# The mixer's gates projected one stage earlier, block by block, and kept in HBM

### What does this kernel compute?

```python
def _mixer(x, w_in, conv_w, w_bc, D_skip, w_out):      # x: normalised rows, width 192
    proj = x @ w_in
    gate, vraw, params = jnp.split(proj, [384, 768], axis=-1)
    conv = <causal depthwise convolution of vraw, 4 taps>
    v = silu(conv)
    bc = (v @ w_bc).reshape(Bsz, T, 6, 2, 8)
    Bm, Cm = _l2norm(bc[..., 0, :]), _l2norm(bc[..., 1, :])
    A, dt = softplus(p[..., 0]), sigmoid(p[..., 1])    # p = params by head
    S = 1.0 / (1.0 + dt * dt * A)
    # scan over tokens, per head, state 8 x 64:
    #   z  = s * (z - d * a * xs + d * B u);  xs = xs + d * z;  y = C xs
    gated = (y + D_skip * u) * silu(gate)
    return gated.reshape(Bsz, T, 384) @ w_out
```

### What was edited?

The projection of the gates and their Silu leave the mixer. In the stage of the step kernels each of the first 112 steps now also does one block of them: two matmuls on TensorE ahead of the turns of that step, one Silu on ScalarE, and one store of 120 x 384 values (184 KB) to `gate_rows` in HBM, issued by ScalarE. The transposed rows `xt` that they need are loaded there, four blocks a load. The mixer loads each block's gates back, two blocks ahead of use, and has one PSUM bank less. The mixer's constants and the scaled weights are loaded ahead of the step kernels' work and stay in SBUF. Semaphores of a stage that has ended are cleared by SyncE and used again. The `sem` helpers of all stages now call `stage_sem`.

```diff
+        self.used, self.spent, self.clear = [], [], []
+
     def constants(self, n):
 
         self.const_before += 16 * n
         return self.const_before
 
     def phase(self):
+
+
+        self.clear, self.spent, self.used = self.clear + self.spent, self.used, []
         return ExitStack()
+
+    def clear_spent(self, eng):
+        for s in self.spent:
+            eng.sem_clear(s)
...
+    def stage_sem(self, name):
+        s = self.clear.pop(0) if self.clear else self.sem(name)
+        self.used.append(s)
+        return s
...
+        self.ident = sp.sb(ctx, "st_ident", [128, 128])
+        self.wg = sp.sb(ctx, "st_wg", [K2, 2, 2 * DI])
+        self.n1 = sp.sb(ctx, "st_n1", [K2, 2])
+        self.wbc = sp.sb(ctx, "st_wbc", [128, 3, EP])
+        self.wout = sp.sb(ctx, "st_wout", [128, 3, D])
+        self.cw = sp.sb(ctx, "st_cw", [128, 3, 4])
+        self.dskip = sp.sb(ctx, "st_dskip", [L, H])
+        self.block_mask = sp.sb(ctx, "st_block_mask", [EP, DI])
+        self.step_mask = sp.sb(ctx, "st_step_mask", [EP, EP])
+        self.head_col = sp.sb(ctx, "st_head_col", [H * NS, H])
+
+
+def step_kernels(nc, sp, c, params, xt, kern_rows, gate_rows, steps):
...
-        ident = sb("ident", [128, 128])
+        ident, wg, n1 = steps.ident, steps.wg, steps.n1
+        xts = sb("xts", [K2, 2, 2, GW])
+        gate = sb("gate", [L, 4, DI])
...
+        b_gate = [sp.ps(ctx, f"kn_gate{i}", [128, 512]) for i in range(2)]
+        s_const, loaded, s_par, s_mem = sp.const, sp.constants(10), sem("par"), sem("mem")
+        s_w, s_gmm, s_gate = sem("w"), sem("gates_mm"), sem("gates")
+        s_xt = [sem("xt0"), sem("xt1")]
+        s_gstore = [sem(f"gates_stored{i}") for i in range(4)]
...
-                eng.dma_start(ident[:, :], c["ident"]).then_inc(s_const, 16)
+                for dst, name in ((ident, "ident"), (n1, "norm1")):
+                    eng.dma_start(dst[:, :], c[name]).then_inc(s_const, 16)
+                eng.dma_start(wg[:, :, :], c["w_in"][:, 0:2 * DI].rearrange("(k p) n -> p k n", p=K2)).then_inc(s_const, 16)
+
+                def load_xt(g):
+                    eng.dma_start(xts[:, g % 2, :, :], xt[:, :, GW * g:GW * g + GW]).then_inc(s_xt[g % 2], 16)
+
+                for g in range(2):
+                    load_xt(g)
+                for dst, name in ((steps.block_mask, "block_mask"), (steps.step_mask, "step_mask"), (steps.head_col, "head_col")):
+                    eng.dma_start(dst[:, :], c[name]).then_inc(s_const, 16)
+                eng.dma_start(steps.cw[:, :, :], c["conv_w"]).then_inc(s_const, 16)
+                eng.dma_start(steps.wbc[:, :, :], c["w_bc"].rearrange("(k p) n -> p k n", p=128)).then_inc(s_const, 16)
+                eng.dma_start(steps.wout[:, :, :], c["w_out"].rearrange("(k p) n -> p k n", p=128)).then_inc(s_const, 16)
+                eng.dma_start(steps.dskip[:, :], c["d_skip"].rearrange("(o h) -> o h", o=1).to_broadcast([L, H])).then_inc(s_const, 16)
                 for g in range(NGRP):
+                    for n in range(2 * g + 2, min(2 * g + 4, NG)):
+                        eng.wait_ge(s_gmm, GT4 * (n - 1))
+                        load_xt(n)
                     eng.wait_ge(s_kept, TG * g + TG)
                     eng.dma_start(steps.kern[:, 0, TG * g:TG * (g + 1), :].rearrange("s t e -> s (t e)"),
                                   stage[:, g % 2, 0, :, :].rearrange("s t e -> s (t e)")).then_inc(s_store[g % 2], 16)
@@ -521,6 +571,7 @@
                                   stage[:, g % 2, 1:CH, :, :].rearrange("s c t e -> s c (t e)")).then_inc(s_store[g % 2], 16)
                 for p in range(2):
                     eng.wait_ge(s_store[p], 32 * ((NGRP + 1 - p) // 2))
+                sp.clear_spent(eng)
...
+                def gates(n):
+                    eng.wait_ge(s_gmm, n + 1)
+                    if n >= 4:
+                        eng.wait_ge(s_gstore[n % 4], 16 * (n // 4))
+                    eng.activation(gate[:, n % 4, :], b_gate[n % 2][0:L, 0:DI], ACT.Silu).then_inc(s_gate, 1)
+
+                def store_gates(n):
+                    eng.wait_ge(s_gate, n + 1)
+                    eng.dma_start(gate_rows[L * n:L * n + L, :], gate[:, n % 4, :]).then_inc(s_gstore[n % 4], 16)
+
                 for t in range(L):
                     g = t // TG
...
+                    if t < NT:
+                        gates(t)
+                    if 0 < t <= NT:
+                        store_gates(t - 1)
                     eng.wait_ge(s_turned, t + 1)
...
+                for n in range(4):
+                    eng.wait_ge(s_gstore[n], 16 * (NT // 4))
 
             @block.vector
             def _(eng):
+                eng.wait_ge(s_const, loaded)
+                for k in range(2):
+                    eng.tensor_scalar(wg[:, k, :], wg[:, k, :], n1[:, k:k + 1], None, ALU.mult).then_inc(s_w, 1)
...
+                def gates(n):
+                    g, j = n // GT4, n % GT4
+                    if j == 0:
+                        eng.wait_ge(s_xt[g % 2], 16 * (g // 2) + 16)
+                    if n >= 2:
+                        eng.wait_ge(s_gate, n - 1)
+                    for kk in range(2):
+                        mm = eng.matmul(b_gate[n % 2][0:L, 0:DI], xts[:, g % 2, kk, L * j:L * j + L], wg[:, kk, 0:DI],
+                                        start=(kk == 0), stop=(kk == 1))
+                    mm.then_inc(s_gmm, 1)
+
+                eng.wait_ge(s_w, 2)
                 for t in range(L):
+                    if t < NT:
+                        gates(t)
                     eng.wait_ge(s_step, 3 * t + 3)
                     heads_turned(t, lambda h: ring[:, t % RING, 1, h, 2:KW])
...
-        ident = sb("ident", [128, 128])
-        wg = sb("wg", [K2, 2, 2 * DI])
-        n1 = sb("n1", [K2, 2])
-        wbc = sb("wbc", [128, 3, EP])
-        wout = sb("wout", [128, 3, D])
-        cw = sb("cw", [128, 3, 4])
-        dskip = sb("dskip", [L, H])
-        block_mask = sb("block_mask", [EP, DI])
-        step_mask = sb("step_mask", [EP, EP])
-        head_col = sb("head_col", [H * NS, H])
+            return sp.stage_sem("mx_" + name)
+
+        ident, wg, wbc, wout, cw, dskip = steps.ident, steps.wg, steps.wbc, steps.wout, steps.cw, steps.dskip
+        block_mask, step_mask, head_col = steps.block_mask, steps.step_mask, steps.head_col
         half = sb("half", [L, 2 * H])
...
-        sg = sb("sg", [L, 4, DI])
+        sg = sb("sg", [L, 2, DI])
...
-        bank = [sp.ps(ctx, f"mx_bank{i}", [128, 512]) for i in range(8)]
-        b_v, b_gate, b_bc, b_u, b_s0, b_s1, b_y, b_st = bank
+        bank = [sp.ps(ctx, f"mx_bank{i}", [128, 512]) for i in range(7)]
+        b_v, b_bc, b_u, b_s0, b_s1, b_y, b_st = bank
         b_s = (b_s0, b_s1)
 
-        s_const, loaded, s_w, s_mem = sp.const, sp.constants(10), sem("w"), sem("mem")
-        s_kern = sem("kernel")
+        s_mem, s_kern = sem("mem"), sem("kernel")
+        s_gate = [sem("gate0"), sem("gate1")]
...
-                for dst, name in ((ident, "ident"), (block_mask, "block_mask"), (step_mask, "step_mask"),
-                                  (head_col, "head_col"), (n1, "norm1")):
-                    eng.dma_start(dst[:, :], c[name]).then_inc(s_const, 16)
-                eng.dma_start(cw[:, :, :], c["conv_w"]).then_inc(s_const, 16)
-                eng.dma_start(wg[:, :, :], c["w_in"][:, 0:2 * DI].rearrange("(k p) n -> p k n", p=K2)).then_inc(s_const, 16)
-                eng.dma_start(wbc[:, :, :], c["w_bc"].rearrange("(k p) n -> p k n", p=128)).then_inc(s_const, 16)
-                eng.dma_start(wout[:, :, :], c["w_out"].rearrange("(k p) n -> p k n", p=128)).then_inc(s_const, 16)
-                eng.dma_start(dskip[:, :], c["d_skip"].rearrange("(o h) -> o h", o=1).to_broadcast([L, H])).then_inc(s_const, 16)
                 xtv = xt.rearrange("p k (b t) -> p k b t", b=B)
 
                 def load_xt(ci, b, p, i):
                     k = ci * B + b
-                    eng.wait_ge(e["gmm"], done(k - 2))
+                    eng.wait_ge(e["vmm"], done(k - 2))
                     src = xtv[:, :, bass.ds(b, 1), bass.ds(ci * L, L)].rearrange("p k o t -> p k (o t)")
                     eng.dma_start(xts[:, p, :, :], src).then_inc(s_xt[p], 16)
+
+                def load_gates(ci, b, p, i):
+                    k = ci * B + b
+                    eng.wait_ge(e["gy"], done(k - 2))
+                    eng.dma_start(sg[:, p, :], tile(gate_rows, ci, b)).then_inc(s_gate[p], 16)
...
-                mixer_turns(eng, in_order((0, load_xt), (3, load_x)), load_kernel)
+                mixer_turns(eng, in_order((0, load_xt), (2, load_gates), (3, load_x)), load_kernel)
+                sp.clear_spent(eng)
...
-                def gates(ci, b, p, i):
-                    k = ci * B + b
-                    eng.wait_ge(e["gmm"], done(k))
-                    eng.wait_ge(e["gy"], done(k - 4))
```

(70 more changed lines are left out.)

### Where does the old version spend its time?

The page is one execution under the profiler, slowest core; times in us unless marked ns, Lnnn a source line. Parts: engine busy times, 40 slices in busy tenths (PEclk is TensorE's granted clock), DMA queues, the critical chain, the costliest instruction groups (busy, mean ns, idle before and its releaser), DMA issues. The chain is left out here.

```text
span 3736.2 us, 66425 instructions
## 1 busy us (share of the span) xinstructions
PE 3183.4 (85%) x17514; PEld 2637.4 (71%) x17514; DVE 2101.5 (56%) x6013; ACT 1156.9 (31%) x3109; POOL 1791.9 (48%) x2303
## 2 busy tenths in 40 slices
PE   8965546438999999999996999999469999999997
PEld 8962215326777777777774888888358888888886
DVE  1125558975777777777774377766634344434432
ACT  0002224223333333333342444444112222222222
POOL 0015524444555555555553166666655455545544
PEclk9985656558999999999998999999679999999999
DMA  6545527433232323223212132332243444344432
GB/s 215 198 159 174 173 80 192 124 98 78 75 85 69 90 69 90 69 79 80 69 45 67 33 97 80 86 91 71 71 92 69 74 77 76 63 72 77 68 62 33
DMA packets 341694, 342.50 MB, mean 92 GB/s; under 512 B 84927, under 2 KB 308768, under 8 KB 340536
## 3 DMA queue, kind: packets, MB, share of 16 engines
q1 hardware_dynamic: 225335, 205.74, 21.4%
q0 software_dynamic: 51200, 57.00, 9.2%
q10 hardware_dynamic: 65057, 78.65, 6.2%
HBM read 159.51 MB, written 178.01 MB: 90 GB/s over the span
## 5 line engine op out<-in xcount | busy, mean ns | idle before, releaser
L1727 POOL DMA_INDIRECT out_rows<-ex_ans,ex_to x256 | 397.0, 1551 | 427.9 <-ACT ex_ans L1755 327.3
L1781 DVE TENSOR_TENSOR ex_ht<-ex_sil,ex_bank 128x512 f32<-128x512 f32 x256 | 175.7, 687 | 318.7 <-ACT ex_sil L1747 318.7
L1831 PE MATMUL ex_bank<-ex_w,ex_ht 128*128 128x192 f32 x2048 | 343.0, 326 | 0.0
L1831 PEld LDWEIGHTS ex_bank<-ex_w,ex_ht 128*128 128x128 f32 x2048 | 336.0, 190 | 4.9
L1747 ACT ACTIVATE ex_sil<-ex_bank 128x512 f32<-128x512 f32 x256 | 153.3, 599 | 501.9 <-PE ex_bank L1820 498.5
L971 DVE SCALAR_TENSOR_TENSOR mx_cv<-mx_vb,mx_cw,mx_cv 128x120 f32<-128x120 f32 x1008 | 294.1, 345 | 0.0
L1301 POOL DMA_INDIRECT slots<-ff_z,ff_sidx x224 | 227.7, 1016 | 134.8 <-issue 69.0
L622 PE MATMUL kn_acc<-kn_ident,kn_ring 112*120 112x112 f32 x726 | 147.1, 373 | 168.6 <-DVE kn_ring L604 150.3
L848 POOL TENSOR_TENSOR mx_rn<-mx_rs,mx_half 120x12 f32<-120x12 f32 x112 | 257.8, 2302 | 21.1 <-POOL mx_rs L845 21.1
L622 PEld LDWEIGHTS kn_acc<-kn_ident,kn_ring 112*120 112x120 f32 x726 | 113.7, 200 | 203.3 <-DVE kn_ring L604 141.9
L915 ACT ACTIVATE mx_vt<-mx_cv 128x360 f32<-128x360 f32 x112 | 56.3, 503 | 568.1 <-DVE mx_cv L971 568.1
(11 more groups left out here) (236 smaller groups left out, 7475.8 us busy)
## 6 DMA issues: line engine op xcount, KB each, us to landing
kern_rows<-st_kern SPq DMA_DIRECT2D x15, 2160.0 KB, 13.2
st_kern<-kern_rows SPq DMA_DIRECT2D x72, 450.0 KB, 4.0
slots<-tk_zeros ACTq DMA_DIRECT2D x8, 3136.0 KB, 11.3
ex_z<-slots SPq DMA_DIRECT2D x64, 392.0 KB, 3.6
nm_h<-h_rows SPq DMA_DIRECT2D x28, 360.0 KB, 4.2
x_rows<-nm_x ACTq DMA_DIRECT2D x28, 360.0 KB, 4.5
hb_rows<-nm_hb SPq DMA_DIRECT2D x28, 360.0 KB, 6.0
x_t<-nm_xts ACTq DMA_DIRECT2D x28, 360.0 KB, 6.8
```

The source lines that it names most:

```text
L1727: eng.indirect_dma_start(out=out[:, :], out_offset=IndirectOffsetOnAxis(ap=to[:, p, j:j + 1], axis=0), in_=ans[:, p, j, :], in_offset=None ...
L1831: ins = eng.matmul(o, ht[:, p, f, 128 * j:128 * j + 128], w2[:, px, f, :], start=(f == 0), stop=(f == NH - 1))
```

### How fast was the old version?

| what | value |
|---|---|
| time, median of 3 runs | 3730.03 us (3727.83 to 3734.94) |
| the profiled execution's own time, and its span | 3737.88 us, 3736.2 us |
| TensorE matmuls busy | 3183.4 us, 85% of the span |
| VectorE, ScalarE, GpSimd busy | 56%, 31%, 48% |
| step kernels, first to last of its steps | about 548 to 822 us |
| mixer, first matmul | 850.3 us |
| mixer's gates matmuls, first and last start | 852.8 and 1993.8 us |
| mean granted clock of TensorE | 0.903 of full |

### What happened to the run time?

The kernel now needs 1.7% more time.

The kernel with the change takes 3793.3 us (median of 4, 3789.19 to 3802.65) against 3732.49 us for the kernel before on the same chip (median of 4). The ratio is 1.0166, with a 95% interval of 1.0142 to 1.019: slower by 61 us. The profiled execution after the change was timed at 3802.65 us, so it lies 9 us above its median; before, the profiled one lies 5 us above.

What follows compares the result with a forecast made beforehand. It took the mixer's block as set by serial work and a ScalarE chain, early steps by TensorE, later ones by VectorE. 56 + 8 + 7 + 2 - 6 - 2 = 65 us slower: 3795 us, range 3760 to 3835.

Steps and rivals of the forecast that it cites:

- The gates' matmuls free nothing in the mixer: Mixer blocks: removing 163 us of gate matmuls gains only 0 to 10 us; a block stays at 10.3 to 10.4 us.
- The sum for the early steps: First 63 steps of the step kernels: 2.4 to 2.6 us each instead of 1.6, 49 to 62 us more in all.
- the TensorE part: Early steps of the step kernels: TensorE needs 0.9 us of turns plus 1.46 us of gates at full clock.
- The later steps cost nothing: Later steps of the step kernels: VectorE's 2.7 us or more a step covers TensorE's 2.4 us if the clock rises.
- The 8 us allowed for a low clock there: Later steps of the step kernels: 8 us more for stretches where the clock does not rise with the denser work.
- The small terms: Around the stages: 7 us more for constants, 2 us more for clearing semaphores, about 6 us less at the mixer's start.
- The constants ahead of the first VectorE work: Ahead of the step kernels' first VectorE work: loading the constants there adds 7 us.
- The mixer's start: Start of the mixer: it loses its constant loads, about 6 us less.
- 2 us had been allowed for semaphores: Clearing semaphores for reuse: 2 us more.
- The strongest way to the other side: Mixer: each block shrinks by the whole 1.46 us, 163 us in all, giving about 3635 us; any faster outcome had chance 0.07.

### Why the number was right and its reason only in part

The time was forecast at 3795 us, slower by 65, and came out at 3793.3 us, slower by 61. A block here is one of the 112 tiles of 120 tokens that the mixer takes one after the other; a step is one of the 120 steps of the stage ahead of it, the step kernels. The gates' work is two matmuls and a Silu for each block.

**The main cause of the outcome.** The move takes work out of a stage that gains nothing by it and puts it into a stage that pays for it. The stage of the step kernels grew from 278.1 to 333.3 us, 55 us, and the mixer's blocks stayed at 10.34 us (before) and 10.40 us (after). Of the 55 us, storing one row of a block's gates in place of 120 gave back 28.2 us, and leaving out the gates' matmuls 19.6 us.

**The gates' matmuls free nothing in the mixer: right, and shown.** The step was that TensorE's 1.46 us of gate matmuls in a block fill a hole, because the next block waits for a chain of ScalarE copies that begins when TensorE has turned (transposed) a block's rows and ends with `mx_crt`. After the change TensorE waits 1.51 us for that copy where it waited 0.38 us. With the gates taken out of the mixer and put nowhere, a block took 10.40 us, with waits of 1.50 and 1.68 us. Not 0 to 10 us were gained, as forecast, but 2.3 us were lost from the first to the last block; the block is a trace longer, 0.06 us. The clock may have a part in that: before, with TensorE 0.96 busy, it was 1.00 in each stretch of 50 us of the mixer's body; after, with TensorE 0.85 busy, it was 0.97 in three of 21.

**The sum for the early steps: right in size, wrong in its parts.** 49 to 62 us were expected for the first 63 steps, because TensorE would need 0.9 us of turns and 1.46 us of gates, 2.4 to 2.6 us a step. Between the stores of step 8 and of step 64 a step took 2.67 us, 1.69 before. But TensorE needs only 1.88 us when nothing stops it, as at the full clock the six turns take 0.74 us and overlap with the gate matmuls. With one row of each block's gates stored, and the matmuls kept, a step took 2.13 us at a clock of 1.00. The step that failed is this term: at the full clock the TensorE part was too large by 0.5 us a step, and the stores, named in the forecast only as something that joins busy DMA engines, had no price of their own. They held up ScalarE and through it TensorE, whose clock was 0.87 over these steps: it worked 2.21 us a step and stood idle for 0.46. Leaving out the matmuls gave back 19.6 us of the stage, leaving out all but one row of each store 28.2 us; with the other already gone they gave back 10.5 and 19.1 us. So the stores gave back more than the matmuls whether they went first or second, and 16.5 us of the 55 stay without either. The two errors cancelled, which is luck: the forecast does not contain the cost that the stores turned out to have.

**How the stores cost.** Every eight steps of the stage already write 2.5 MB of kernels; the gates add 1.5 MB of stores and the transposed rows 0.7 MB of loads, 4.7 MB. In the profile after they move at 206 to 225 GB/s with the DMA engines 0.75 to 0.82 busy, in the kernel without the matmuls at 238 to 245, 0.85 to 0.89 busy. At 240 GB/s they would take 20 us (an estimate), and eight steps took 21.3 us, so the traffic is near its limit but not at it. A gate store took 4.6 us to land in the median and up to 12.2 us, a kernel store 16.1 us. The trace has the landing of 56 of the 112 gate stores: the 28 issued while a kernel store was in flight took 6.6 us in the median, the other 28 took 2.6 us. ScalarE, which also copies the turned rows, waited 82.9 us for its four buffers, and through it TensorE and VectorE waited. Eight buffers removed that wait and 14.5 us of the stage; after that TensorE waited 22.7 us for loads, and the DMA engines moved 259 GB/s. The Trainium skill (DMA: Bandwidth & Descriptors, Issuing engines are not separate DMA queues) says that DMAs started by ScalarE, SyncE or GpSimd run on the same 16 DMA engines and interleave. The traces agree: the gate stores came from ScalarE's queue and the kernel stores from SyncE's, and yet a gate store landed later while a kernel store was in flight (6.6 us against 2.6); one of only 1.5 KB was still waited for up to 3.4 us.

**The later steps cost nothing: right.** From step 64 to the last store the stage lost nothing more and won back 7 us: the delay, less the 7.7 us by which the stage starts later, was 62 us at step 64 and 55 us at the last. The 8 us allowed for a low clock there were not needed, so the whole stage, forecast to grow by 64 us, grew by 55; the clock was 0.84 to 1.00 in stretches of 25 us up to 850 us.

**The small terms.** The constants ahead of the first VectorE work cost 7.8 us (7 forecast). The mixer's start gained 9.0 us (6 forecast): 5.8 us of it up to the first matmul. The other 3.1 us come from the gate matmuls, which are no longer in the way while the clock is low: with the gates taken out of the mixer and nothing else changed, that second part shrank by the same 3.1 us, from 13.1 to 10.0 us. Between the stages 1.1 us were added, where 2 us had been allowed for semaphores. The profiled execution took 7.5 us more in the stages behind the mixer, for which the forecast has no term; without them its trace would be 57 us longer and not 65. That the sum came so close to the measured 61 us is in part luck.

**The strongest way to the other side,** a block that shrinks by the whole 1.46 us and a kernel of 3635 us, did not come: after the change, and with the gates taken out of the mixer alone, a block took 10.40 us and not 8.9.

### What carries over to other kernels?

Before work is moved off the busiest engine of a stage, look at what that engine would do in its place: if the next wait is for a chain that does not contain the work, the engine was filling a hole; here 163 us of matmuls were worth nothing. Price the stage that receives the work by all that comes with it, and add up its DMA traffic: here the store of the results cost more (28.2 us) than the matmuls (19.6 us). Count buffers against the landing time of a store behind the largest transfer in flight (12.2 us here), not against its usual one (4.6 us).

### What did the runs show that was not expected?

- What a stage gains can be lost in the next one, through the clock. Without gate matmuls in the step kernels TensorE was at a clock of 0.50 for that stage's last 100 us, and the untouched mixer behind it took 1169.8 us (all stores) and 1172.3 us (one row stored). With them it took 1148.8 and 1156.7 us. With all stores, 6.5 of the 21 us lie at the mixer's start: from the first to the third block it took 27.7 us in place of 21.2, with the clock still at 0.50; with one row stored there is hardly a difference there (27.1 and 26.8 us). The rest lies later, where the clock fell below 1.00 in 7 and 6 of 21 stretches of 50 us, against 3 and 4. Why it dipped more often so much later is open. As a whole, 3803.5 us without the matmuls (ratio to before 1.0193, 1.0176 to 1.021) and 3793.3 us with them (1.0166, 1.0142 to 1.019) can't be told apart: less work in the program bought nothing.
- The DMA engines moved 259 GB/s over 100 us at a busy share of 0.91, the most in any stretch of 100 us looked at here.
- An untouched stage became 32 us slower (549.9 to 581.8 us) when the gates' work was taken out of the mixer: VectorE stood idle 9 times for 56.1 us in all with nothing for it to wait for, and the instruction queue q14 carried 93 packets instead of 69. The cause is open. Whoever judges a variant by its whole time alone would have taken these 32 us for a loss in the mixer.
